# A graph layer with a mixture of experts: from the degrees to the first scatter, in another order

**Profile.** One profiled execution on the slowest core, in us unless ns is written; L12 is line 12 of the kernel. 1 busy time (PEld: TensorE's weight loads), 2 busy tenths in 40 slices (PEclk: granted clock), 3 DMA queues, 4 the chain that ended last, 5 costly groups with the idle time before them and its releaser, 6 DMA issues.

```text
span 1674.1 us, 32575 instructions
## 1 busy us (share of the span) xinstructions
PE 1443.3 (86%) x8152; PEld 1154.3 (69%) x8152; DVE 1308.5 (78%) x4705; ACT 641.7 (38%) x1673; POOL 1122.8 (67%) x868
## 2 busy tenths in 40 slices
PE   5999967789988878899999999989644959999996
PEld 4777755455555656787888878878532428999996
DVE  5888859899988877887888988888423976777876
ACT  6777553222222222333333333333220655444443
POOL 6111228888888888888888888888883213666776
PEclk9999969999999897999999999999876979999998
DMA  9920057777676777777777777777768940000000
GB/s 292 411 119 0 1 170 90 98 97 90 85 91 88 88 91 89 102 104 98 99 106 100 102 100 99 104 96 97 94 74 223 333 127 15 25 25 25 25 25 28
DMA packets 161772, 172.64 MB, mean 103 GB/s; under 512 B 16053, under 2 KB 155746, under 8 KB 161672
## 3 DMA queue, kind: packets, MB, share of 16 engines
q0 software_dynamic: 78336, 71.34, 38.3%
q1 hardware_dynamic: 81472, 98.40, 17.9%
q10 hardware_dynamic: 1864, 1.85, 0.4%
HBM read 61.20 MB, written 110.32 MB: 102 GB/s over the span
## 4 chain that ended last, share of the span: by engine, by line
PE 34%; DMA 29%; issue 14%; POOL 9%; DVE 8%; ACT 2%; DVEq 1%; POOLq 1%; SPq 0%; ACTq 0%
DMA sums_d<-arena,rows_to 27%; POOL sums_d L650 8%; PE bank L1808 8%; PE bank L1795 8%; PE bank L1579 6%; PE bank L1594 3%; PE bank L1692 2%; PE bank L1659 1%; PE bank L1681 1%; PE bank L1754 1%; DVE hT L1200 1%; ACT h L898 1%; DMA arena<-sums_d 1%; DVE h L1232 1%; PE bank L1586 1%
## 5 line engine op out<-in xcount | busy, mean ns | idle before, releaser
L650 POOL DMA_INDIRECT sums_d<-arena,rows_to x544 | 853.7, 1569 | 195.0 <-issue 113.8
L1659 PE MATMUL bank<-arena,hT 128*128 128x256 f32 x1088 | 274.6, 398 | 0.0
L919 ACT COPY arena<-bank 128x512 f32<-128x512 f32 x272 | 159.4, 586 | 294.8 <-PE bank L1659 270.8
L617 POOL TENSOR_TENSOR rstd<-var,half_power 128x1 f32<-128x1 f32 (+2 forms) x87 | 63.6, 731 | 273.4 <-ACT var L850 139.6
L1659 PEld LDWEIGHTS bank<-arena,hT 128*128 128x128 f32 x1088 | 209.3, 201 | 27.9 <-issue 0.3
L912 ACT COPY hT<-bank 128x512 f32<-128x512 f32 x136 | 79.7, 586 | 310.2 <-PE bank L1649 310.2
L1669 PE MATMUL bank<-h,hT 128*128 128x294 f32 (+2 forms) x480 | 145.1, 398 | 49.7 <-DVE h L1232 45.3
L1649 PEld LDWEIGHTS bank<-hT 128*128 128x128 f32 x1088 | 146.9, 199 | 52.7 <-issue 38.0
L1649 PE MATMUL bank<-hT 128*128 128x128 f32 x1088 | 153.1, 286 | 19.3 <-issue 13.6
L1252 DVE TENSOR_SCALAR h<-iota,hT 128x128 f32<-128x128 f32 x441 | 162.1, 369 | 0.0
L1200 DVE TENSOR_SCALAR hT<-iota,edge 128x128 f32<-128x128 f32 x544 | 159.0, 375 | 0.0
(11 more groups left out here) (241 smaller groups left out, 3076.2 us busy)
## 6 DMA issues: line engine op xcount, KB each, us to landing
sums_d<-hT SPq DMA_DIRECT2D x40, 640.0 KB, 11.1
arena<-sums_d SPq DMA_DIRECT2D x96, 256.0 KB, 4.1
arena<-table_d SPq DMA_DIRECT2D x136, 128.0 KB, 2.5
sums_d<-arena,rows_to POOLq DMA_INDIRECT x544
h<-table_d SPq DMA_DIRECT2D x54, 128.0 KB, 3.4
out_dram<-edge SPq DMA_DIRECT2D x12, 512.0 KB
table_d<-h SPq DMA_DIRECT2D x6, 896.0 KB, 4.2
x<-in_x_dram SPq DMA_DIRECT2D x5, 896.0 KB
```

What stands on the lines that cost most here:

```text
L650: pool.indirect_dma_start(out=sums_d[j], out_offset=bass.IndirectOffsetOnAxis(ap=rows_to[:, n, j:j + 1], axis=0), in_=sums[:, n * K + j, : ...
L919: nc.scalar.copy(sums[:, n * K + 2 * c:n * K + 2 * c + 2, :], bank[2 + c][:, :].rearrange("p (k n) -> p k n", n=D)).then_inc(s_sums, 1)
L1659: last = mm(bank[2 + c][:, (j % 2) * D:(j % 2 + 1) * D], mixT[:, n % 2, j, :], window[:, n * K + (j if gathered else 0), :], start=True, s ...
```

**Timings so far.**

| | before |
|---|---|
| median of 3 runs | 1674.87 us |
| the profiled execution | 1675.71 us |
| its span in the trace | 1674.1 us |
| mean granted TensorE clock | 0.944 |
| busy: TensorE | 1443.3 us (86%) |
| busy: VectorE | 1308.5 us (78%) |
| busy: GpSimd | 1122.8 us (67%) |
| busy: ScalarE | 641.7 us (38%) |
| scatter DMAs, L650 | 544, 1569 ns each |

**Task.**

```python
# x (6250, 256); src, dst (100000,), sorted by dst; edge_weight (100000,)
def gnn(x, edge_val, W, b, edge_row, edge_col):          # edge_row = src, edge_col = dst
    n = x.shape[0]
    support = x @ W + b
    self_idx = jnp.arange(n)
    rows = concatenate([edge_row, self_idx]); cols = concatenate([edge_col, self_idx])
    vals = concatenate([edge_val, ones(n)])
    deg = segment_sum(vals, cols, n)
    d_inv_sqrt = deg ** (-0.5)
    xs = support * d_inv_sqrt[:, None]                   # the "table"
    msgs = xs[cols] * vals[:, None]
    agg = segment_sum(msgs, rows, n)                     # the "scatter"
    return agg * d_inv_sqrt[:, None]
x = x + gnn(layernorm(x), edge_weight, W, b, src, dst)
x = x + ffn(layernorm(x))                                # 8 experts, the two best ones used for all tokens
```

**Modification.**

- VectorE makes the one-hots in seven groups of seven tiles, each behind the root of the same number.
- `oh_a` lies higher in the arena, so that windows 0 to 2 don't touch it; only window 3, the first sums and the ranks wait for the copy (`s_copied`).
- VectorE, ScalarE and TensorE no longer wait for the table ahead of the turns; the DMA queue waits for it just before the first window. VectorE copies the one-hots after `messages` of block 0.
- TensorE multiplies block 0 before it fetches the rows of block 2.
- Ranking takes place in turns 1 to 3 and not 0 to 2; packing and rebuilding come one turn later too.
- ScalarE makes the upper part of the sources (`src_hi`) before the second part of the weights.

```diff
-    R0 = HC // RB // RU // S4
+    RS = S4
+    R0 = (RS + HC // RB // RU) // S4
...
-        oh_a = part(arena, 0, [NT, HC], bf16)
+        oh_a = part(arena, 2312, [NT, HC], bf16)
...
# DMA queue
-            sp.wait_ge(s_early, 16 * EARLY)
-            sp.wait_ge(s_table, 16 * (XCH + 1 - EARLY))
-            sp.wait_ge(s_copied, 1)
...
                 for n, at in enumerate(starts_of):
+                    if like == 0 and n == 0:
+                        table_written()
+                    if like == 0 and n == S4 - 1:
+                        sp.wait_ge(s_copied, 1)
...
# ScalarE
+                    act.wait_ge(s_nat, 2)
+                    nc.scalar.copy(src_hi[0:Q, :], src_n[0:Q, :]).then_inc(s_split, 1)
                     act.wait_ge(s_rest, 1)
                     split_w(1, rest)
-
-                    act.wait_ge(s_nat, 2)
-                    nc.scalar.copy(src_hi[0:Q, :], src_n[0:Q, :]).then_inc(s_split, 1)
...
             def sums_out(b, n):
+                if isinstance(b, int) and b == 0:
+                    act.wait_ge(s_copied, 1)
...
-            act.wait_ge(s_early, 16 * EARLY)
-            act.wait_ge(s_table, 16 * (XCH + 1 - EARLY))
...
# VectorE
             for t in range(NT):
+                if t % CT == 0:
+                    dve.wait_ge(s_dis, t // CT + 2)
                 last = nc.vector.tensor_scalar(oh_a[:, t, :], tile_b, float(t), None, ALU.is_equal)
...
-            dve.wait_ge(s_early, 16 * EARLY)
-            nc.vector.tensor_copy(oh_t..., oh_a...).then_inc(s_copied, 1)
-            dve.wait_ge(s_table, 16 * (XCH + 1 - EARLY))
...
                     messages(i, n)
-                    if bl < PB0:
+                    if bl == 0:
+                        dve.wait_ge(s_early, 16 * EARLY)
+                        nc.vector.tensor_copy(oh_t..., oh_a...).then_inc(s_copied, 1)
+                    if RS <= bl < PB0:
                         for k in range(RU):
-                            ranked(RU * bl + k)
+                            ranked(RU * (bl - RS) + k)
                     if bl == PB0 - 1:
                         buckets()
+                    if bl == PB0:
+                        dve.wait_ge(s_table, 16 * (XCH + 1 - EARLY))
...
# TensorE
+                    if bl == 2:
+                        msgs(0, 0, 1, gathered)
                     wait_from(pe, s_same, b)
                     src_rows(q, n % 2)
                     if bl >= 1:
                         mix(b - 1, (n - 1) % 2)
-                    if bl < PB0:
+                    if RS <= bl < PB0:
+                        if bl == RS:
+                            pe.wait_ge(s_copied, 1)
                         for k in range(RU):
-                            ranks(RU * bl + k)
+                            ranks(RU * (bl - RS) + k)
...
-                    if bl >= 2:
+                    if bl >= 3:
                         msgs(b - 2, (n - 2) % S4, i + n // 2, gathered)
...
-            pe.wait_ge(s_copied, 1)
```

More of the change, by code:

```diff
@@ L105, in gnn_ffn_kernel @@
     coff = [sum(cols[:s]) for s in range(NS)]
-    assert NBC % S4 == 0 and NPB % S4 == 0 and HC == RB * RU * R0 * S4 and PU * S4 % NBUF == 0
+    assert NBC % S4 == 0 and NPB % S4 == 0 and HC == RB * RU * (PB0 - RS) and PU * S4 % NBUF == 0
     XCH = 7
@@ L255, in gnn_ffn_kernel @@
         assert HC % RB == 0 and RB * NT <= 512
-        oh_a = part(arena, 0, [NT, HC], bf16)
+        oh_a = part(arena, 2312, [NT, HC], bf16)
+        assert 2 * K * D + D <= 2312 and 2312 + NT * HC // 2 <= 8 * GP
         srci_i = part(scratch, 5 * GP, [HC], i32)
@@ L322, in gnn_ffn_kernel @@
         s_dis = sem("s_dis")
-        s_nat = sem("s_nat")
+        s_nat, s_place = sem("s_nat"), sem("s_place")
         s_starts, s_starts_d, s_starts_r = sem("s_starts"), sem("s_starts_d"), sem("s_starts_r")
@@ L464, in _, with table_written @@
             sp.dma_start(table_d[NFULL * P:N, :], h[0:TAIL, NFULL, :]).then_inc(s_table, 16)
-            sp.wait_ge(s_early, 16 * EARLY)
-            sp.wait_ge(s_table, 16 * (XCH + 1 - EARLY))
             sp.wait_ge(s_starts_r, 16)
-            sp.wait_ge(s_copied, 1)
             sp.wait_ge(s_flag, 1)
             sp.wait_ge(s_degall, 1)
+            def table_written():
+                sp.wait_ge(s_early, 16 * EARLY)
+                sp.wait_ge(s_table, 16 * (XCH + 1 - EARLY))
             def own_in(u, ul, n):
@@ L1053, in _ @@
             nc.vector.tensor_tensor(as_blocks(place_n[0:Q, :]), as_blocks(dst_n[0:Q, :]),
-                                    start.unsqueeze(2).broadcast_to([Q, G // K, K * P]), ALU.subtract).then_inc(s_nat, 1)
+                                    start.unsqueeze(2).broadcast_to([Q, G // K, K * P]), ALU.subtract).then_inc(s_place, 1)
             dve.wait_ge(s_turned, 2)
@@ L1158, in _ @@
             me.link(nc.vector.scalar_tensor_tensor(out=rest_of, in0=spare, scalar=far[:, 1:2], in1=rest_of, op0=ALU.mult, op1=ALU.add))
-            dve.wait_ge(s_early, 16 * EARLY)
-            nc.vector.tensor_copy(oh_t.rearrange("p t c -> p (t c)"), oh_a.rearrange("p t c -> p (t c)")).then_inc(s_copied, 1)
-            dve.wait_ge(s_table, 16 * (XCH + 1 - EARLY))
             def chosen_rank(j):
@@ L1266, in dve_turn @@
                     messages(i, n)
-                    if bl < PB0:
+                    if bl == 0:
+                        dve.wait_ge(s_early, 16 * EARLY)
+                        nc.vector.tensor_copy(oh_t.rearrange("p t c -> p (t c)"), oh_a.rearrange("p t c -> p (t c)")).then_inc(s_copied, 1)
+                    if RS <= bl < PB0:
                         for k in range(RU):
-                            ranked(RU * bl + k)
+                            ranked(RU * (bl - RS) + k)
                     if bl == PB0 - 1:
                         buckets()
+                    if bl == PB0:
+                        dve.wait_ge(s_table, 16 * (XCH + 1 - EARLY))
                     if 0 <= bl - PB0 < NPB:
@@ L1557, in _ @@
                     last.then_inc(s_seg, 1)
-                    pe.wait_ge(s_nat, 3)
+                    pe.wait_ge(s_place, 1)
                 for half in range(2):
```

**Outcome.** The kernel needs nearly the same time, 0.4% less.

| | before | after |
|---|---|---|
| median of 6 runs | 1674.62 us | 1667.87 us |
| lowest to highest | 1672.02 to 1674.88 | 1666.18 to 1669.11 |
| span of the profiled execution | 1674.1 us | 1666.2 us |
| first scatter starts | 248.96 us | 243.93 us |
| last scatter starts | 1266.75 us | 1260.13 us |

The ratio is 0.996 (95% interval 0.995 to 0.9971): 6.7 us faster, between 4.9 and 8.4. A scatter costs what it did. In the page of the kernel after, the group of scatters reads

What follows compares the result with a forecast made beforehand. GpSimd's scatter queue was taken to set the pace: block 1 near 236.6 plus 6.6 us put the first scatter at 243.2, a gain of 5.7 us, hence 1669.2 us, between 1666.3 and 1672.8.

Steps and rivals of the forecast that it cites:

- The scatter queue sets the pace: GpSimd's queue of 544 indirect DMAs: fills 1021 us from the first scatter, so the end moves by what that moves.
- The first root is late: GpSimd's first root, started with 6.51 us of one-hots, is 6.4 us late; paced, it ends near 206.2.
- The table then lands 5 us sooner, and the flag 1.5 us later: After scaling and counting: table near 232.3 instead of 237.3 us; flag slips by about 1.5 us, to 228.
- From the flag to the row matmuls 1.2 us: Ahead of block 0: 1.2 us from the flag to the row matmuls, which then take 1.0 us.
- Block 1 starts on VectorE near 236.6 us: VectorE, after block 0 and the one-hot copy: block 1 starts near 236.6 us, where it started at 242.24.
- The copy of the one-hots stands in the path with 3.2 us: VectorE between blocks 0 and 1: the copy adds 3.2 us to the sum leading to the first scatter.
- last term: Block 1's start on VectorE to the first scatter: 6.6 us, with TensorE still at half clock, giving 243.2.
- The source split gains nothing: First stage: moving the source split gains nothing, as GpSimd reaches it only after its own constants.
- Ranking a turn later fits in: Turns under the scatter queue: ranking one turn later fits, as the queue's tail has a light turn to spare.
- The strongest rival: Twelve packing turns: TensorE's clock averages 0.88, they last some 12 us longer, about 1681 us; slower overall was given 0.04.

**Why the prediction was right, and where one of its steps was not.**

The forecast was 1669.2 us, 5.7 us faster; the kernel took 1667.87, 6.7 us faster by the ratio. The main cause: the first of 544 scatter DMAs starts at 243.93 instead of 248.96 us, and since the queue of GpSimd is full from the first one to the last (no two starts lie more than 2.2 us apart, where 1.85 is the usual), these 5.0 us come off the end. 0.7 of them were there at the first root already, which starts at 203.93 instead of 204.67 us and drifts by up to 0.8 us between kernels with the same first stage; the other 4.3 us are what the change removed between the first root and the first scatter.

- *The scatter queue sets the pace, so the end moves with its start.* Right. In seven other traces of this study it takes 1015.8 to 1017.3 us from the first to the last scatter wherever it starts. The Trainium skill, "DMA: Bandwidth & Descriptors", section "SWDGE vs HWDGE vs iDMA", says that GpSimd itself computes the descriptors of such DMAs; the traces agree as far as they go, with 1.54 us on GpSimd for each and 0.30 us between. The prediction's 1021 us from 248.96 end at 1270 and not at its 1269; the last scatter of the kernel before started at 1266.75 us, which changes nothing in the argument.
- *The first root is late because the one-hots run beside it, and paced it ends near 206.2 us.* Right, but the 6.4 us that the prediction calls its lateness are its whole length; it was 4.9 us late. It took 6397 ns, with the row of 49 one-hots begun 0.16 us ahead of it, and takes about 1490 ns when they are paced, ending at 205.4; with the pacing alone added to the kernel before, the seven roots took 10.2 us instead of 14.9. The Trainium skill, "SBUF — State Buffer", section "Who interferes with whom", has VectorE in its two-port modes and GpSimd exclude each other from a shared pair of ports, whoever issues first holding it for one whole instruction. The trace agrees that GpSimd is held up, but not for one instruction: the first root ended 0.05 us behind the last of 49 back-to-back one-hots, while the second had started at its usual time. And a paced group, issued about 0.07 us behind the start of a root, ran at its usual 0.13 us an instruction beside it.
- *The table then lands 5 us sooner, and the flag 1.5 us later.* Right: the first window, which waits for the table, was asked for at 232.3 us (the table was expected at 232.3), the flag was out at 228.05 (228 expected). Counting takes 18.3 us on TensorE, against 17.8 before, from a later start.
- *From the flag to the row matmuls 1.2 us.* Too short: they came 2.42 us behind the flag. The 1.2 us had been read off behind the copy, which TensorE had waited for in the kernel before. In both kernels it reads the flag and branches only behind its last wait, so this doesn't explain the difference, and the size is not steady: 1.8 us behind the flag with the pacing taken out and 2.3 to 2.4 in the other changed kernels, and 1.2, 1.2 and 1.6 us behind the copy in the three traces where the copy stands ahead of the turns. Its cause was not isolated.
- *Block 1 starts on VectorE near 236.6 us.* It started at 237.66, later mostly by the short term above. The prediction's own terms add up to 236.4, not to its 236.6.
- *The copy of the one-hots stands in the path with 3.2 us.* Wrong: this is the step that failed. With the copy moved to ScalarE, VectorE started block 1 at 234.5 instead of 237.7 us, but the first scatter stayed at 243.89 and the time at 1668.43 us. TensorE ends last there, as the trace reads; no run changed its order alone. It works off the product of block 0 first, 3.78 us at half clock, then the rows of block 2, and mixes block 1 only at 240.66; ScalarE takes the sums of block 0 at 242.39, only after its copy of that mix. The granted clock in the kernel after (us; PE, PEld, DVE, ACT, POOL busy; clock, DMA share, GB/s):

```profile
212.00:226.00 14.00, 13.38 (x114) 12.23 (x113) 2.71 (x19) 13.26 (x35) 2.11 (x2) 0.50 1.00 329
226.00:232.00 6.00, 1.33 (x8) 0.29 (x6) 3.11 (x11) 0.00 (x0) 0.00 (x0) 0.50 0.49 155
232.00:241.00 9.00, 7.84 (x22) 5.37 (x23) 8.49 (x32) 0.68 (x2) 0.00 (x0) 0.50 0.20 58
241.00:250.00 9.00, 8.54 (x67) 7.04 (x66) 8.32 (x44) 4.68 (x10) 5.16 (x4) 1.00 0.37 61
```

  It is 0.50, the 1.2 GHz level, up to 241 us, and 1.00, 2.4 GHz, from there; the next product takes 1.89 us. TensorE had done almost nothing for 4.2 us before the row matmuls. The Trainium skill, "TensorE: Matmul & The Clock Gate", section "What's actually happening", has an idle engine at the half clock by default; the rows agree, with 0.50 from 226 to 232 us. But the half clock was there before the idle time, through the counting matmuls of one column each, in which the profile shows TensorE busy for 13.38 of 14 us. The prediction had the half clock in its last term.

  The two paths, VectorE's with the copy and TensorE's with the product, are within 1.3 us of each other: the one-hots of block 1 were ready at 239.4, and TensorE got to them at 240.66. That the sum came out at 243.2 for the first scatter, against 243.93, is luck in part: it was added up along the path that did not end last, with block 1 put 1.1 us too early and the rest, 6.3 us instead of 6.6, 0.3 us too long.
- *The source split gains nothing.* Right: put back alone, 1667.64 us and the same start of the degrees, 24.40 us.
- *Ranking a turn later fits in.* Right, and it was more than neutral: with the ranks put back into turns 0 to 2 and all else changed, the first scatter came at 248.87 and the kernel took 1673.6 us, 1.0003 of the kernel before. The ranks then stand behind the copy and ahead of the first mix, and take all of the gain. The prediction left the ranks out of its sum, but didn't say that the whole gain hangs on it.
- *The strongest rival: a clock of 0.88 in the packing turns, and about 1681 us.* It didn't come. Over the stretch of the packing matmuls the clock was 0.94 in both kernels, and GpSimd was busy as long; the first row is of the kernel before, the second of the kernel after:

```profile
321.00:673.00 352.00, 302.29 (x1331) 210.47 (x1330) 304.67 (x1425) 89.58 (x199) 294.35 (x190) 0.94 0.71 91
346.00:698.00 352.00, 305.33 (x1331) 213.24 (x1331) 305.01 (x1426) 89.36 (x199) 294.36 (x190) 0.94 0.71 92
```

What the prediction did not weigh is how its parts depend on each other. Pacing the one-hots alone gave 2.1 us at the first scatter (0.9986 in time), everything but the pacing 1.6 us (0.9984), and both 5.0 us. Alone, the early table meets an engine that still waits for the copy and the flag, and the early block 0 meets a table that isn't there.

Of the 6.7 us, 4.3 are explained by the change and 0.7 by an earlier first root that was not traced to it. The other 1 to 2 us lie inside the queue (1015.8 to 1016.4 us in the five kernels with the table's wait out of the engines' way, 1016.7 to 1017.8 in the three traces without that) and behind it (406.1 us against 407.4, where two traces of the kernel before have 407.4 and 406.8). Neither was isolated, and they are of the size by which the median of the kernel before moves.

**What to carry to other kernels.**

Where a full queue runs to the end of a stage, look only at what starts it, and follow every branch into that first start: here table, flag, copy and TensorE's order lay within a few microseconds, and removing one alone brought the first scatter forward by less than half of what both did. When a wait is taken off a path, price what came in under it anew, the issue of an engine above all, and at the clock that the engine will have then. An instruction that is far longer than its equals (6397 against 1474 ns) can be a wait for another engine that is shown as busy time: look at what ends when it ends.

**What the hardware showed that was not expected.**

- A root of GpSimd beside 49 back-to-back VectorE instructions of 0.13 us each ended 4.9 us late, 0.05 us behind the last of them, though the next root had started at its usual time and ended late too. Yet a root of 1.49 us and a group of seven such instructions of 1.01 us, issued when the root before ended, overlapped without loss: the roots kept a spacing of 1.45 us. A group so issued is over before the root beside it ends.
- The same bf16 copy of 11760 elements a partition took 3.21 us on VectorE and 9.97 us on ScalarE.
- The first scatter of GpSimd starts 0.94 to 0.95 us behind the end of the copy that it waits for, in all eight traces; the wait shown before it can name another instruction that ended at that moment, as it does in the kernel after.
